# Feed-forward layers of a two-layer macaron network: the residual addition a unit later, most of the layer norm on ScalarE, statistics for the next stage at the end; weight loads and splits moved into the first feed-forward layer

**Profile.** One profiled execution on the slowest core, in us unless ns is written; L12 is line 12 of the kernel. 1 busy time (PEld: TensorE's weight loads), 2 busy tenths in 40 slices (PEclk: granted clock), 3 DMA queues, 4 the chain that ended last, 5 costly groups with the idle time before them and its releaser, 6 DMA issues. The chain is left out here.

```text
span 2077.1 us, 32008 instructions
## 1 busy us (share of the span) xinstructions
PE 1545.9 (74%) x10355; PEld 871.5 (42%) x10355; DVE 1483.7 (71%) x3141; ACT 865.7 (42%) x2102; POOL 1021.2 (49%) x1332
## 2 busy tenths in 40 slices
PE   0556389999999999999965554249748888761596
PEld 0334233334333333333323444227437767651373
DVE  4888677777777777777758887438567777773484
ACT  0111345444544445454422222037336667630372
POOL 0111346666565666565632222747435555627473
PEclk9889689999999999999986886569879999975698
DMA  6000000000000000000000000223400000002235
GB/s 199 0 0 1 1 11 23 23 23 22 21 21 22 24 23 22 22 21 21 24 19 0 1 0 6 72 70 108 126 1 1 1 1 1 1 11 72 75 109 156
DMA packets 90179, 70.51 MB, mean 34 GB/s; under 512 B 16608, under 2 KB 84640, under 8 KB 90016
## 3 DMA queue, kind: packets, MB, share of 16 engines
q1 hardware_dynamic: 75776, 44.05, 7.9%
q0 software_dynamic: 8704, 18.89, 2.7%
q10 hardware_dynamic: 5536, 5.52, 0.9%
HBM read 29.32 MB, written 22.30 MB: 25 GB/s over the span
## 5 line engine op out<-in xcount | busy, mean ns | idle before, releaser
L625 DVE TENSOR_REDUCE at_nmax<-at_score 128x1 f32<-128x512 f32 x512 | 329.9, 686 | 143.3 <-PE at_score L749 143.3
L713 ACT ACTIVATE at_pT<-at_turned 128x512 f32<-128x512 f32 x512 | 277.9, 595 | 342.8 <-PE at_turned L777 342.8
L611 POOL TENSOR_TENSOR m_rows<-m_rows,at_pT 128x512 f32<-128x512 f32 x256 | 319.5, 1269 | 95.0 <-ACT at_pT L713 95.0
L611 POOL TENSOR_TENSOR m_rows<-at_pT 128x512 f32<-128x512 f32 x128 | 160.2, 1271 | 227.6 <-ACT at_pT L713 227.6
L825 PE MATMUL at_pv<-at_pT,at_v 128*64 128x512 f32 x1024 | 261.7, 611 | 0.3 <-DVE at_oT L655 0.3
L1016 POOL DMA_INDIRECT by_token<-m_ysb,m_dest x144 | 137.9, 957 | 88.3 <-DVE m_ysb L1096 54.1
L1010 POOL DMA_INDIRECT by_expert<-m_rows,m_slot x128 | 123.5, 965 | 73.5 <-issue 38.4
L419 PE MATMUL f_gate<-m_wguT,f_xqT 128*128 128x352 f32 x128 | 63.3, 583 | 104.2 <-DVEq L337 102.8
L365 POOL TENSOR_TENSOR f_hq<-f_hg,f_hsc 128x704 f32<-128x704 f32 x32 | 44.3, 1384 | 195.2 <-DVEq L341 195.2
L115 DVE TENSOR_SCALAR la_xn<-la_y,la_ln_mean,la_ln_rstd 128x128 f32<-128x128 f32 x192 | 81.5, 485 | 53.6 <-POOLq L1438 53.6
L381 ACT ACTIVATE f_silu<-f_gate 128x704 f32<-128x704 f32 x32 | 24.2, 757 | 220.5 <-PE f_up L420 220.5
(11 more groups left out here) (311 smaller groups left out, 3665.4 us busy)
## 6 DMA issues: line engine op xcount, KB each, us to landing
m_rows<-m_rows SPq DMA_DIRECT2D x512, 32.0 KB, 1.8
m_xin<-by_expert SPq DMA_DIRECT2D x144, 72.0 KB
m_rows<-by_token SPq DMA_DIRECT2D x32, 256.0 KB, 4.8
by_token<-m_ysb,m_dest POOLq DMA_INDIRECT x144, 2.4
m_x<-in_x SPq DMA_DIRECT2D x8, 256.0 KB, 4.9
by_expert<-m_rows,m_slot POOLq DMA_INDIRECT x128, 2.3
out_x<-m_x SPq DMA_DIRECT2D x8, 256.0 KB, 3.9
by_expert<-m_pad SPq DMA_DIRECT2D x18, 72.0 KB, 1.6
```

The lines of the kernel that those rows point to most:

```text
L611: done = nc.gpsimd.tensor_tensor(acc, before, pT[g % 2][:, head, kt, :], ALU.add)
L625: nc.vector.tensor_reduce(nmax[:, head * DH + qt:head * DH + qt + 1], score[head][:], AX.X, ALU.max, negate=True)\
L713: nc.scalar.activation(pT[g % 2][:, head, kt, :], turned[head][:], ACT.Exp).then_inc(exp_done, 1)
```

**Timings so far.**

| what | value |
|---|---|
| median of 3 executions | 2076.28 us (2074.09 to 2078.01) |
| the profiled execution, its time / its span | 2078.86 us / 2077.1 us |
| TensorE (PE) busy | 1545.9 us, 74% |
| VectorE (DVE) busy | 1483.7 us, 71% |
| GpSimd (POOL) busy | 1021.2 us, 49% |
| ScalarE (ACT) busy | 865.7 us, 42% |
| load stage | 0 to 36 us |
| ffn0 | 36 to 222 us |
| norm0 | 222 to 253 us |
| attn | 253 to 1078 us |
| ffn1 | 1078 to 1269 us |
| moe0, lin, moe1, finish | 1269 to 2077 us |

**Task.**

```python
x = L0_attn_x                                   # (8, 512, 128) float32
x = x + 0.5 * ffn(layernorm(x), w_gate, w_up, w_down)        # I = 352
x = x + attn(layernorm(x), Wq, Wk, Wv, Wo, bo)               # 16 heads of 64
x = x + 0.5 * ffn(layernorm(x), w_gate, w_up, w_down)        # the same weights
x = x + 0.5 * moe(layernorm(x), Wg, W1, W2, W3)              # 8 experts, top 2
x = x + linear_attn(layernorm(x), w_qkv, w_out, b_out, gamma, beta)   # 6 layers
x = x + 0.5 * moe(layernorm(x), Wg, W1, W2, W3)

def ffn(x, w_gate, w_up, w_down):
    h = silu(fp4_linear(x, w_gate)) * fp4_linear(x, w_up)
    return fp4_linear(h, w_down)

def fp4_linear(x, w):          # both rounded to the FP4 grid in blocks of 16
    return einsum('bsk,nk->bsn', fp4_quant_dequant(x), fp4_quant_dequant(w))
```

**Change tried.** In `ffn_stage`, the addition of a down product to x is done one unit later, right after h of the following unit. The norm of the second group is applied on VectorE before the loop; that of the third and fourth groups is applied on ScalarE, in 16 activations a group (8 with the negative mean as bias, 8 with the reciprocal deviation as scale), spread over units 1 to 3 of the groups before. At the end of a feed-forward layer VectorE takes the `bn_stats` of x for the next stage, of 30 tiles before the last addition and of 2 after it; the load stage (all 32 tiles) and the attention stage (4 tiles after each addition to x) do the same, and the stages that follow read them. The ten loads of later weights go from ScalarE's queue in the load stage to SyncE's queue in ffn0. The split of the attention weights goes from norm0 to ffn0. `norm_stage` gets four buffers instead of two, half of its tiles are normalised on ScalarE, and the low part is made by VectorE straight from PSUM instead of by GpSimd from a copy.

```diff
@@ load_stage, block.scalar
-                act.wait_ge(loaded, 80)
-                act.wait_ge(mem["x_loaded"], 16 * NB)
-                act.dma_start(mem["w12T"][:, :, 0:EH], dram["w1T"]).then_inc(mem["moe_w_loaded"], 16)
...
-                act.dma_start(mem["boutb"][:], dram["b_out"].to_broadcast([P, DEPTH, P])).then_inc(mem["l1_w_loaded"], 16)
-
                 act.wait_ge(turned, 3)
@@ load_stage, block.vector
                 dve.wait_ge(mem["x_loaded"], 16 * NB)
+                for t in range(NT):
+                    nc.vector.bn_stats(mem["x_stats"][:, t, :], mem["x"][:, t, :])
@@ ffn_stage
+        if summed:
+            lnw["stats"], lnw_rest["stats"] = mem["x_stats"][:, 0:GT, :], mem["x_stats"][:, GT:NT, :]
...
             @block.sync
             def _(sp):
                 clear_spent(sp, mem)
+                if dram is None:
+                    return
+                sp.dma_start(mem["w12T"][:, :, 0:EH], dram["w1T"]).then_inc(mem["moe_w_loaded"], 16)
...
+                sp.dma_start(mem["boutb"][:], dram["b_out"].to_broadcast([P, DEPTH, P])).then_inc(mem["l1_w_loaded"], 16)
@@ ffn_stage, block.vector
-                    xt = mem["x"][:, g * GT:(g + 1) * GT, :]
                     if g == 0:
-                        layer_norm(nc, ch, xt, xn[:], lnw)
+                        layer_norm(nc, ch, mem["x"][:, 0:GT, :], xn[:], lnw, summed)
                     else:
-                        ch.link(ln_apply(nc, xt, xn[:], lnw_rest, (g - 1) * GT))
+                        if g > 1:
+                            dve.wait_ge(xn_done, g - 1)
                         dve.wait_ge(xq_done, g)
...
                 x_part(0, ch)
-                ln_stats(nc, ch, mem["x"][:, GT:NT, :], lnw_rest)
+                ln_stats(nc, ch, mem["x"][:, GT:NT, :], lnw_rest, summed)
+                nc.vector.tensor_scalar(shift[:], lnw_rest["mean"][:], -1.0, None, ALU.mult).then_inc(known, 1)
+                ch.link(ln_apply(nc, mem["x"][:, GT:2 * GT, :], xn[:], lnw_rest))
...
                         nc.vector.sem_inc(h_done, 1)
                         if n >= 2:
+                            add(n - 1)
                             dve.wait_ge(hq_done, n - 1)
                         fp4_grid(nc, ch, h[:].rearrange("p t i -> p (t i)"), hg[i][:], hsc[i][:], w)
                         nc.vector.sem_inc(hg_done, 1)
                         if v == 0 and g + 1 < GROUPS:
                             x_part(g + 1, ch)
-                        if n:
-                            add(n)
+                add(UNITS - 1)
+                dve.wait_ge(added, UNITS - 1)
+                for t in range(NT - UT):
+                    nc.vector.bn_stats(mem["x_stats"][:, t, :], mem["x"][:, t, :])
                 add(UNITS)
+                dve.wait_ge(added, UNITS)
+                for t in range(NT - UT, NT):
+                    nc.vector.bn_stats(mem["x_stats"][:, t, :], mem["x"][:, t, :])
@@ ffn_stage, block.scalar
+                def norm(g, first, last):
+                    for k in range(first, last):
+                        c = (g - 1) * GT + k % GT
+                        if k < GT:
+                            done = nc.scalar.activation(xn[:, k, :], mem["x"][:, GT + c, :], ACT.Identity, bias=shift[:, c:c + 1])
+                            if k == GT - 1:
+                                done.then_inc(centred, 1)
+                                act.wait_ge(centred, g - 1)
+                        else:
+                            done = nc.scalar.activation(xn[:, k - GT, :], xn[:, k - GT, :], ACT.Identity, scale=lnw_rest["rstd"][:, c:c + 1])
+                    if last == 2 * GT:
+                        done.then_inc(xn_done, 1)
...
-                    g = n // UPG
-                    if n % UPG == 1 and g + 1 < GROUPS:
+                    g, v = divmod(n, UPG)
+                    if v == 1 and g + 1 < GROUPS:
                         x_out(g + 1, (g + 1) % 2)
+                    if v and g + 2 < GROUPS:
+                        if v == 1:
+                            act.wait_ge(xg_done, g + 2)
+                        norm(g + 2, 6 * v - 6, min(6 * v, 2 * GT))
                     if n < len(splits):
@@ norm_stage
-                ln_stats(nc, ch, mem["x"][:], lnw)
+                ln_stats(nc, ch, mem["x"][:], lnw, summed)
...
+                    for t in (0, 2):            # VectorE; t in (1, 3) is an Identity activation on ScalarE
+                        c = b * TPB + t
+                        last = nc.vector.tensor_scalar(xn[b % RING][:, t, :], mem["x"][:, c, :], lnw["mean"][:, c:c + 1],
+                                                       lnw["rstd"][:, c:c + 1], ALU.subtract, ALU.mult)
+                    last.then_inc(xn_dve, 1)
+                    if b >= 2:
+                        low(b - 2)
...
-                act.wait_ge(*w_loaded)
-                weights_high(splits, 0)
...
@@ attn_stage, block.vector, add_x
+                    dve.wait_ge(x_added, b + 1)
+                    for t in range(b * TPB, (b + 1) * TPB):
+                        nc.vector.bn_stats(mem["x_stats"][:, t, :], mem["x"][:, t, :])
@@ macaron_kernel
-            "ffn0": lambda: ffn_stage(nc, mem, "f0"), "norm0": lambda: norm_stage(nc, mem, "n0", attn_splits, (mem["attn_w_loaded"], 16 * 5)),
-            "attn": lambda: attn_stage(nc, mem, "at"), "ffn1": lambda: ffn_stage(nc, mem, "f1", moe_splits),
-            "moe0": lambda: expert_stage(nc, mem, "m0", sums=True),
+            "ffn0": lambda: ffn_stage(nc, mem, "f0", attn_splits, (mem["attn_w_loaded"], 16 * 5), dram, True), "norm0": lambda: norm_stage(nc, mem, "n0", True),
+            "attn": lambda: attn_stage(nc, mem, "at"), "ffn1": lambda: ffn_stage(nc, mem, "f1", moe_splits, (mem["moe_w_loaded"], 16 * 4), None, True),
+            "moe0": lambda: expert_stage(nc, mem, "m0", summed=True, sums=True),
```

More of the change, by code:

```diff
@@ L116, in ln_apply, with layer_norm @@
     return last
-def layer_norm(nc, ch, src, dst, w):
-    ln_stats(nc, ch, src, w)
+def layer_norm(nc, ch, src, dst, w, summed=False):
+    ln_stats(nc, ch, src, w, summed)
     ch.link(ln_apply(nc, src, dst, w))
@@ L267, in load_stage, with ffn_stage @@
         mem["spent"] = s.sems
-def ffn_stage(nc, mem, tag, splits=()):
+def ffn_stage(nc, mem, tag, splits=(), w_loaded=None, dram=None, summed=False):
     UT = 2
@@ L284, in ffn_stage @@
         xn = s.sb("xn", [P, GT, P])
+        shift = s.sb("shift", [P, NT - GT])
         xg = s.sb("xg", [P, GT * P])
@@ L296, in ffn_stage @@
         (chain, xg_done, xq_done, x_turned, xqT_ready, gu_done, silu_done, h_done, hg_done, hq_done, h_turned,
-         hqT_ready, down_done, added, padded, w_scaled, w_hi) = (s.sem(n) for n in (
+         hqT_ready, down_done, added, padded, w_scaled, w_hi, known, centred, xn_done) = (s.sem(n) for n in (
              "chain", "xg_done", "xq_done", "x_turned", "xqT_ready", "gu_done", "silu_done", "h_done", "hg_done",
-             "hq_done", "h_turned", "hqT_ready", "down_done", "added", "padded", "w_scaled", "w_hi"))
+             "hq_done", "h_turned", "hqT_ready", "down_done", "added", "padded", "w_scaled", "w_hi", "known", "centred", "xn_done"))
         GROUPS = NT // GT
@@ L306, in _ @@
                 clear_spent(sp, mem)
+                if dram is None:
+                    return
+                sp.dma_start(mem["w12T"][:, :, 0:EH], dram["w1T"]).then_inc(mem["moe_w_loaded"], 16)
+                sp.dma_start(mem["w12T"][:, :, EH:2 * EH], dram["w2T"]).then_inc(mem["moe_w_loaded"], 16)
+                sp.dma_start(mem["w3T"][:], dram["w3T"].rearrange("e (j p) d -> p e j d", p=P)).then_inc(mem["moe_w_loaded"], 16)
+                sp.dma_start(mem["wgT"][:], dram["wgT"]).then_inc(mem["moe_w_loaded"], 16)
+                sp.dma_start(mem["wqkv"][:], dram["w_qkv"].rearrange("l d n -> d l n")).then_inc(mem["l1_w_loaded"], 16)
+                sp.dma_start(mem["wv1T"][:], dram["wv1T"].rearrange("l c d -> c l d")).then_inc(mem["l1_w_loaded"], 16)
+                sp.dma_start(mem["wout"][:], dram["w_out"].rearrange("l c j -> c l j")).then_inc(mem["l1_w_loaded"], 16)
+                sp.dma_start(mem["gammaT"][:], dram["gammaT"]).then_inc(mem["l1_w_loaded"], 16)
+                sp.dma_start(mem["betaT"][:], dram["betaT"]).then_inc(mem["l1_w_loaded"], 16)
+                sp.dma_start(mem["boutb"][:], dram["b_out"].to_broadcast([P, DEPTH, P])).then_inc(mem["l1_w_loaded"], 16)
             @block.vector
@@ L391, in x_out @@
                         nc.scalar.copy(xqT[k][:, j * HALF:(j + 1) * HALF], turn_x[:]).then_inc(xqT_ready, 1)
+                def norm(g, first, last):
[10 more added lines that the diff above has]
+                        done.then_inc(xn_done, 1)
                 x_out(0, 0)
                 silu_gate(0)
+                act.wait_ge(known, 1)
                 for n in range(UNITS):
@@ L406, in _ @@
                         if n == 0:
-                            act.wait_ge(mem["moe_w_loaded"], 16 * 4)
```

(58 more changed lines are left out.)

**Predicted.** VectorE was taken to pace the feed-forward layers and ScalarE's issue queue to end the load stage; 15 + 34 + 14 - 4 + 1.7 + 3.5 = 64 us less gave 2012 us, between 2001 and 2027 us.

**After the run.** Run time went down by 2.8%.

The changed kernel took 2016.72 us (median of 4 executions, 2013.94 to 2020.34) against 2075.19 us for the kernel before in the same comparison: a ratio of 0.9719, interval 0.9697 to 0.9741, or 58 us less. In a second comparison the ratio was 0.9721 (0.9698 to 0.9743).

What follows compares the result with a forecast made beforehand.

Steps and rivals of the forecast that it cites:

- The loads held the load stage: End of the load stage: without ten DMA issues ahead of ScalarE's copies it ends near 22.6 us, 13.4 us less.
- Statistics under a wait: End of a feed-forward layer: 30 tiles' statistics hide in the 6.40 us wait, 0.6 us follow the last addition.
- norm0: Norm stage after the first feed-forward layer: loses 6.28 us of statistics and some 3 us of slowed steps, about 14 us less.
- moe0: First expert stage: loses its statistics, about 3.5 us of them ahead of its first scatter.
- ffn0: First feed-forward layer: net 17 us less, and 1.65 us less at its start; 18.65 us in the stage table.
- the norm of three groups off VectorE's path: Each feed-forward layer: normalising pass of 2.87 us and a 0.53 us wait a group, three times, 10 us less.
- the waits for the down product: Each feed-forward layer: 2.48 us three times and 0.37 us in some ten other units, 11 us less.
- a silu that ScalarE's longer list makes 1 us late three times: Unit 1 of a group in each feed-forward layer: ScalarE's norm, splits and copies meet, silu 1 us late three times.
- The saving of a plain unit: Some ten other units of each feed-forward layer: a wait of 0.37 us each goes.
- ffn1: Second feed-forward layer: net 17 us less, and it starts 1.65 us sooner; 18.7 us in the stage table.
- attn: Attention stage: pays 8 times for four bn_stats, mostly under TensorE, 4 us more.

**Why the prediction was right, and where a step missed.**

The forecast was 2012 us, 64 us less, between 2001 and 2027 us; the kernel took 2016.72 us, 58 us less than the 2075.19 us of before beside it. The main cause of the gain is that waits and open work of VectorE went from the edges of stages and from its turns in the feed-forward layers: 13 us at the end of the load stage, 14.7 us in norm0, 12.6 and 17.3 us in the two layers and 3.5 us in moe0, while VectorE's busy time in the whole kernel fell by only 16 us. Putting single parts back in the changed kernel cost 12.6 us (the loads on ScalarE's queue), about 10 us (the statistics), about 10 us (the norm) and 11 us (the addition), each uncertain by some 5 us; the stages of the traces give 14, 10, 9 to 12 and 8 to 11 us.

- **The loads held the load stage.** Forecast 13.4 us, measured 12.95 us. With the loads alone put back, VectorE waited 14.63 us for ScalarE at the end of the stage and ffn0 began at 37.01 instead of 23.06 us. Issued by SyncE inside ffn0 they cost that layer nothing (173.79 us with them, 173.72 us without).
- **Statistics under a wait.** It was said that 30 of 32 `bn_stats` hide in the wait of 6.40 us for the last down product. They do: 5.9 us of them left 0.47 us of it, and with the statistics put back norm0 was 6.3 us longer and moe0 3.9 us. The terms of norm0 (14 us forecast, 14.7 measured) and moe0 (3.5 and 3.5) stood. Of norm0's 14.7 us, 6.3 are statistics and 3.6 are two steps that took 1.90 and 2.15 us beside GpSimd's subtractions and now take 0.2 us; its loop over the tiles went from 17.8 us (235.61 to 253.44) to 13.0 us (200.23 to 213.22). Those last 4.8 us are read from the traces alone: no run puts the old loop back, so it isn't shown which of the four buffers, ScalarE's half of the tiles and the low part on VectorE they come from.
- **ffn0 was mis-sized, the step that missed.** It was forecast to give 18.65 us and gave 12.57: the norm of three groups off VectorE's path was put at 10 us, the waits for the down product at 11 us, less 3 us for a silu that ScalarE's longer list makes 1 us late three times; the start of the layer was to give 1.65 us and 0.6 us of statistics to be added at its end. The norm gave 9.4 us (the first unit of a group took 3.3, 2.9 and 3.2 us less); the pass of the second group is still VectorE's, but stands before the loop, where VectorE waits 4.1 us for silu even so. The waits for the down product inside the loop fell from 11.7 to 5.1 us, some 6.5 us and not the 8 us net. And two VectorE steps of 0.19 and 0.53 us took 2.09 and 2.34 us beside GpSimd's subtraction of the attention weights, 3.7 us more. The sum had counted some 3 us of such slowed steps as a gain of norm0 and put none here, where the change moved the split. With those subtractions alone moved away ffn0 took 3.1 us less: the stretch of the second step was open, that of the first was given back in the next unit, where VectorE waited for silu and the down product, and the rest came in other units. The saving of a plain unit was also smaller, 0.22 us (7.20 to 6.98) and not 0.37: a gap of 0.14 us stays between the last rounding step and `f_h`, the product of silu and up (174.66 to 174.80 us), where before the wait stood.
- **ffn1 nearly as forecast**, 17.3 of 18.7 us, though this stage took between 171.3 and 174.2 us in four traces with the same instructions. ScalarE's norm is worth less than its 3.2 us a group there: its six activations and the split of the expert weights made one down product begin 0.7 us after `f_h` and not 1.1 us ahead of it. With the norm put back on VectorE, ffn1 was 2.1 to 5.1 us longer, by which trace it is compared with; ffn0 was 6.8 us longer.
- **attn was over-charged.** 4 us were put down for four `bn_stats` in each of eight turns; attn grew by 0.67 us, and taking them out changed nothing (825.21 against 825.18 us). TensorE is busy 810 of the 825 us there, and VectorE has room.
- **What made up for the miss.** In the profiled execution the 6 us missing in ffn0 were nearly covered by attn's 3.3 us and by 3.65 us in lin, which was not changed at all. In eight traces with the same instructions lin took 326.5 to 332.4 us, so those 3.65 us can't be called an effect. Without them the spans differ by 60 us, and the medians by 58. That the span fell by 63.8 us, almost the 64 us forecast, is in this part luck.

The stretched steps agree with the Trainium skill, page "SBUF — State Buffer", section "Who interferes with whom": VectorE and GpSimd share one pair of ports, `tensor_scalar` may take it, a `tensor_tensor` with two SBUF inputs contends with GpSimd's reads, and whoever comes second "fully blocks" until the other's instruction ends. Here the `tensor_scalar` at 62.77 us ended at 64.86 us, with GpSimd's instruction (62.69 to 64.81 us), and with the subtractions in norm0 three steps of 0.2 us took 2.15 us each.

What stays open: how far the mean granted clock of TensorE explains that ffn1 of the same instructions took 174.2 us twice and 171.3 and 171.9 us in two variants that differ only in earlier stages (clock 0.78 and 0.79 against 0.82). In one unit it can be seen: the same twelve matmuls, each time after 1.92 us of idle TensorE, took 2.46 us at a granted clock of 0.61 and 1.60 us at 1.00. Nothing was run that holds the clock fixed, and the kernel before has one trace only, so the 17.3 us of ffn1 carry the same uncertainty of 3 us.

**What to carry to other kernels.**

Work that a later stage needs is free in the tail of the stage before, if an engine stands waiting there: look for the last long wait of a stage and for the first open work of the next. Loads for later stages belong on a queue whose engine has nothing else to do in that stage, since ten issues on ScalarE held a whole stage for 13 us. When work moves to an engine that is half idle, count what it does between two of its own deadlines, not its share of busy time, and count which of VectorE's steps will run beside a new GpSimd instruction.

**What the runs showed of the hardware.**

A VectorE step of 0.2 us beside a GpSimd subtraction (128x1024, 2.1 us) can wait for all of it, as often as GpSimd starts a new one: 2.17, 2.15 and 2.15 us in a row, for steps with two inputs in SBUF. Other steps aren't touched: a multiplication with one input in PSUM took its usual 0.89 us at 76.49 us, beside a subtraction that ran from 75.88 to 78.19 us, and 32 `bn_stats` took 6.28 us in the kernel before, 2.3 us of it beside the subtractions, and 6.29 us in the load stage with GpSimd idle for most of them. It goes the other way too: the subtraction that began at 81.15 us, while VectorE's multiplication of two SBUF operands (80.78, 0.89 us) still ran, took 2.51 us instead of 2.12.

The ten loads took ScalarE's queue from 14.36 to 33.20 us to issue in the kernel before, and two of them, of the expert weights' third matrix and of the gate's weights, 5.12 and 5.62 us of it.

The same activation instructions on ScalarE, 128x128, took 1.86 us for six in a row, 0.31 us each, and this feed-forward layer needs two of them a tile, where VectorE's pass over eight tiles took 2.14 us (0.27 us a tile) with GpSimd idle, and 2.87 to 3.25 us in the feed-forward layers of the kernel before, beside GpSimd's multiplication of 1.38 us.
